# Second layer of a routed block: one product for the rounded rows and their rest, and the last logits ahead of the units

### What does this kernel compute?

```python
def ffn(x, weight, scale, expert_masks, router_w):       # x is normalised
    probs = softmax(einsum('bsd,ed->bse', x, router_w))
    top1_w, top1_idx = max(probs), argmax(probs)
    w_scaled = clip(round(weight / 0.5), -1, 1) * scale[:, None]
    for e, mask_e in enumerate(expert_masks):             # 32 experts
        y = einsum('bsi,oi->bso', x, w_scaled * mask_e)
        out = where(top1_idx == e, y * top1_w, out)
    return out

x = x + 0.5 * ffn(layernorm(x), ...)
x = x + attn(layernorm(x), ...)                           # gates, a decaying sum along the sequence
x = x + 0.5 * ffn(layernorm(x), ...)
```

### What does the change do?

In the second layer a unit's transposed rows go into one tile, for each expert of a tile 64 columns of rounded rows and 64 of their rest, without zeros. One product per expert and half of the inputs (8 in a unit instead of 16) gives both parts' results, the rounded rows' on partitions 0 to 63 and the rest's on 64 to 127. A unit's results fill two banks of PSUM; VectorE copies one and ScalarE the other, unscaled, into one of four slots. Two sends of 256 KB put the parts side by side into rows of 2 KB. GpSimd gathers rows of 2 KB, and VectorE adds the two parts, scales the sum and adds it to x. GpSimd's writing of zeros goes. The last group's transposes and logits now stand ahead of all units, and only unit 0's product stands ahead of its ranks. The code for tokens beyond an expert's 64 rows, which these inputs do not enter, is changed to match and left out here.

```diff
 # ScalarE: rounding, and half of the results
-                    act.wait_ge(zeroed, 2)
-                    act.copy(own_halves(xw_hi, b), XT[b][:, :].rearrange("p (m h c) -> p m h c", h=2, c=PW)).then_inc(xt_out, 1)
+                    act.copy(xw[:, b, :, :, 0, :], XT[b][:, :].rearrange("p (m e c) -> p m e c", e=WAVES, c=PW)).then_inc(xt_out, 1)
+            def copy_results(q):
+                i = q % SLOTS
+                if q >= SLOTS:
+                    act.wait_ge(y_sent[i], sent(1, i, q // SLOTS))
+                act.wait_ge(y_full, PAIRS + q + 1)
+                act.copy(yp[:, i, WAVES:2 * WAVES, :], OP[q % 2][1][:, :].rearrange("p (e d) -> p e d", e=WAVES)
+                         ).then_inc(y_copied, 1)
...
-            for q in range(FIRST_UNITS):
-                round_rows(1, q)
             copy_T_ffn(1, 3)
-            round_rows(1, FIRST_UNITS)
-            exponentials(1)
-            for q in range(FIRST_UNITS + 1, PAIRS):
-                round_rows(1, q)
+            round_rows(1, 0)
+            round_rows(1, 1)
+            for q in range(PAIRS):
+                copy_results(q)
+                if q == 0:
+                    exponentials(1)
+                if q + 2 < PAIRS:
+                    round_rows(1, q + 2)
 # VectorE: the rest, the other half of the results, the parts
-                    dve.tensor_tensor(own_halves(xw_lo, b), XT[b][:, :].rearrange("p (m h c) -> p m h c", h=2, c=PW),
-                                      own_halves(xw_hi, b), ALU.subtract).then_inc(xt_lo, 1)
+                    dve.tensor_tensor(xw[:, b, :, :, 1, :], XT[b][:, :].rearrange("p (m e c) -> p m e c", e=WAVES, c=PW),
+                                      xw[:, b, :, :, 0, :], ALU.subtract).then_inc(xt_lo, 1)
+            def copy_results(q):
+                i = q % SLOTS
+                if q >= SLOTS:
+                    dve.wait_ge(y_sent[i], sent(1, i, q // SLOTS))
+                dve.wait_ge(y_full, PAIRS + q + 1)
+                dve.tensor_copy(yp[:, i, 0:WAVES, :], OP[q % 2][0][:, :].rearrange("p (e d) -> p e d", e=WAVES)
+                                ).then_inc(y_out, 1)
+            def join_parts(t):
+                y = y_back(1, t)
+                dve.wait_ge(taken[t], 2 * 16)
+                dve.tensor_tensor(y[:, 0:D], y[:, 0:D], y[:, D:2 * D], ALU.add).then_inc(joined, 1)
+            def scale_parts(t):
+                y = y_back(1, t)
+                dve.wait_ge(joined, t + 1)
+                dve.tensor_tensor(y[:, 0:D], y[:, 0:D], scale_b[:, :], ALU.mult).then_inc(rescaled, 1)
+            def add_result(t):
+                dve.wait_ge(rescaled, t + 1)
+                add_ffn(1, t, out_done)
...
-            units(0, FIRST_UNITS - 1)
+            low_rows(1, 0)
             choose(1, 3)
-            units(FIRST_UNITS - 1, FIRST_UNITS)
+            low_rows(1, 1)
             number(1, 3)
...
-            for t in range(TILES):
-                add_ffn(1, t, out_done)
+            for t in range(WAVE_TILES + 2):
+                if t < WAVE_TILES:
+                    join_parts(t)
+                if 0 < t <= WAVE_TILES:
+                    scale_parts(t - 1)
+                if t > 1:
+                    add_result(t - 2)
+            for t in range(WAVE_TILES, TILES):
+                join_parts(t)
+                scale_parts(t)
+                add_result(t)
 # TensorE
-                    for s in range(2):
-                        for h in range(2):
+                    for m in range(2):
+                        for e in range(WAVES):
                             for k in range(KC):
-                                at = ((s * KC + k) * 2 + h) * P
-                                for n, part in enumerate((halves(xw_hi), halves(xw_lo))):
-                                    ins = pe.matmul(O[b][:, s * D:(s + 1) * D], part[:, b, at:at + P],
-                                                    w_exp[:, (2 * (2 * q + s) + h) % E, k, :],
-                                                    start=(h == 0 and k == 0 and n == 0),
-                                                    stop=(h == 1 and k == KC - 1 and n == 1))
+                                ins = pe.matmul(OP[b][m][:, e * D:(e + 1) * D],
+                                                xw[:, b, m * KC + k, e].rearrange("p h c -> p (h c)"),
+                                                w_exp[:, (WAVES * (2 * q + m) + e) % E, k, :],
+                                                start=(k == 0), stop=(k == KC - 1))
...
             ranks_before(1, 2)
+            transpose_ffn(1, 3)
             ranks(1, 2)
+            logits(3)
+            rows_transposes(1, 0)
+            rows_transposes(1, 1)
+            ranks_before(1, 3)
             pe.wait_ge(x2_done, 2 * GROUPS)
-            units(0, FIRST_UNITS - 1)
-            transpose_ffn(1, 3)
-            logits(3)
-            units(FIRST_UNITS - 1, FIRST_UNITS)
-            ranks_before(1, 3)
+            product(1, 0)
+            pe.wait_ge(st_done, KC * GROUPS)
             ranks(1, 3)
             counts(1)
-            units(FIRST_UNITS, PAIRS)
+            units(1, PAIRS)
 # SyncE: sends and loads
+            def send_parts(q):
+                i, v = q % SLOTS, 2 * WAVES * q
+                sp.wait_ge(y_out, PAIRS + q + 1)
+                sp.wait_ge(y_copied, q + 1)
+                for h in range(2):
+                    sp.dma_start(yp_half[:, v:v + 2 * WAVES, h * D:(h + 1) * D], yp[h * PW:(h + 1) * PW, i]
+                                 ).then_inc(y_sent[i], 16)
+            def units():
+                for q in range(PAIRS):
+                    send_parts(q)
+                    if q == HALF * WAVES - 1:
                         scattered_wave(sp, 1)
-                        load_rows(L, WAVE_CHUNKS)
-                        load_rows(L, WAVE_CHUNKS + 1)
-                    if L == 1 and 1 < c < WAVE_CHUNKS:
-                        load_rows(L, WAVE_CHUNKS + c)
+                        for c in range(WAVES):
+                            load_rows(1, WAVE_CHUNKS + c)
+                    elif q % HALF == HALF - 1 and HALF * WAVES < q < WAVE_UNITS:
+                        load_rows(1, WAVE_CHUNKS + q // HALF)
 # GpSimd: gathers
-                pool.indirect_dma_start(yt[L][:, t, :], None, ys_dram,
+                rows = E * P if L == 0 or t >= WAVE_TILES else E * PW
+                pool.indirect_dma_start(y_back(L, t), None, (ys_dram if L == 0 else yp_dram)[0:rows, :],
                                         bass.IndirectOffsetOnAxis(ap=row[:, t:t + 1], axis=0),
-                                        bounds_check=LAST_ROW, oob_is_err=False).then_inc(done, 16)
+                                        bounds_check=rows - 1, oob_is_err=False).then_inc(done, 16)
```

More of the change, by code:

```diff
@@ L25 @@
 TEST_TURN = 5
-FIRST_UNITS = 2
 FLAG_TURN = 11
@@ L64, in macaron_block @@
     xs_tiles = xs_dram.rearrange("(e p) d -> p e d", p=P)
+    yp_dram = nc.dram_tensor("result_parts", (E * P, 2 * D), F32, kind="Internal").ap()
     ys_tiles = ys_dram.rearrange("(e p) d -> p e d", p=P)
     xs_half = xs_dram.rearrange("(v p) d -> p v d", p=PW)
-    ys_half = ys_dram.rearrange("(v p) d -> p v d", p=PW)
+    yp_half = yp_dram.rearrange("(v p) d -> p v d", p=PW)
     out_rows = out.rearrange("b s d -> (b s) d").rearrange("(t p) d -> p t d", p=P)
@@ L98, in macaron_block @@
         xfT = sb("xfT", [P, KC, GT])
+        with nc.sbuf_tensor("yp", [P, SLOTS, 2 * WAVES, D], F32) as yp:
+            pass
         xa_hi = sb("xa_hi", [P, 2, KC, GT], F32R)
@@ L109, in macaron_block, with y_back @@
         lgT = work[0:E, :, 0, :]
[L111 to L122, removed]
+        back = [work[:, :, :, :].rearrange("p a k t -> p (a k t)").rearrange("p (t d) -> p t d", d=2 * D),
+                ring[:, :, :].rearrange("p t d -> p (t d)").rearrange("p (t d) -> p t d", d=2 * D)]
+        def y_back(L, t):
+            return ring[:, t, :] if L == 0 else back[t // WAVE_TILES][:, t % WAVE_TILES, :]
         w_raw = work[:, 0:2].rearrange("p a k t -> p (a k t)").rearrange("p (w k d) -> p w k d", w=4, k=KC)
@@ L126, in macaron_block @@
         xs_hi, xs_lo = (tile[:, 0].rearrange("p k t -> p (k t)").rearrange("p (b c) -> p b c", b=2) for tile in (xa_hi, xa_lo))
-        xw_hi = sb("xw_hi", [P, 2, KC, GT], F32R)
-        xw_lo = sb("xw_lo", [P, 2, KC, GT], F32R)
+        xw = sb("xw", [P, 2, 2 * KC, WAVES, 2, PW], F32R)
         one = load[:, :, :, :].rearrange("p b k t -> p (b k t)")
@@ L133, in macaron_block @@
         x_one, y_one = (one[:, KC * (P + 2 * D) + i * D:KC * (P + 2 * D) + (i + 1) * D] for i in range(2))
+        y_rest = one[:, KC * (P + 2 * D) + 2 * D:KC * (P + 2 * D) + 3 * D]
+        y_parts = one[:, KC * (P + 2 * D) + D:KC * (P + 2 * D) + 3 * D]
         w_nat = sb("w_nat", [P, KC, D])
@@ L179, in macaron_block @@
         O = [psum("O0"), psum("O1")]
+        OP = [O, PJ[1:]]
         RT = psum("RT")
@@ L187, in macaron_block @@
```

(146 more changed lines are left out.)

### Where does the old version spend its time?

How to read it: one execution, slowest core, us unless ns; L and a number is a source line. 1 busy time by engine, 2 the same in 40 slices (tenths; PEclk the granted TensorE clock), 3 DMA queues, 4 the chain that set the end, 5 groups by cost and what they waited for, 6 DMA issues and landing times.

```text
span 239.8 us, 3172 instructions
## 1 busy us (share of the span) xinstructions
PE 160.7 (67%) x1022; PEld 134.5 (56%) x1022; DVE 158.7 (66%) x412; ACT 88.2 (37%) x147; POOL 83.2 (35%) x87
## 2 busy tenths in 40 slices
PE   3996410089769300699999998888588999994000
PEld 2542300079659300378888887675488999994000
DVE  5838888747898806679997776566436755566331
ACT  2775397413924100555645335205413212220000
POOL 1675777000000047783101011443250600570470
PEclk9999555559999955579999999799659999999555
DMA  6999998499985513321000000214720487766664
GB/s 193 331 428 327 421 424 366 146 382 410 378 298 175 178 36 98 88 82 49 0 4 0 0 0 3 88 45 142 251 89 4 153 289 245 228 202 205 217 180 126
DMA packets 26754, 43.64 MB, mean 182 GB/s; under 512 B 2288, under 2 KB 22896, under 8 KB 25072
## 3 DMA queue, kind: packets, MB, share of 16 engines
q1 hardware_dynamic: 23664, 35.04, 40.8%
q0 software_dynamic: 3072, 8.39, 11.0%
HBM read 24.55 MB, written 18.87 MB: 181 GB/s over the span
## 4 chain that ended last, share of the span: by engine, by line
PE 44%; issue 14%; DVE 12%; POOL 12%; DMA 12%; ACT 3%; POOLq 2%; SPq 0%; DVEq 0%; ACTq 0%
PE O L1096 6%; POOL rows_by_expert L387 6%; PE O L1107 6%; PE PV L1163 5%; PE PG L1163 5%; PE PQ L1163 5%; PE XT L1082 4%; DMA ring<-rows_by_expert 4%; POOL work L391 3%; PE O L1176 3%; PE XT L998 2%; DMA rows_by_expert<-xf,row 2%; PE XT L974 2%; POOL ring L391 2%; DVE xa_lo L766 2%
## 5 line engine op out<-in xcount | busy, mean ns | idle before, releaser
L387 POOL DMA_INDIRECT rows_by_expert<-xf,row x32 | 31.6, 988 | 33.6 <-DVE row L695 25.5
L1107 PE MATMUL O<-w_exp,xw_hi 128*128 128x256 f32 x128 | 33.1, 298 | 1.3 <-DVE xw_lo L768 1.3
L1082 PE MATMUL XT<-ident,ring 128*128 128x128 f32 x128 | 21.3, 297 | 17.8 <-DMA ring<-rows_by_expert 17.8
L391 POOL DMA_INDIRECT ring<-results_by_expert,row x16 | 16.3, 1019 | 48.8 <-issue 48.8
L1107 PE MATMUL O<-w_exp,xw_lo 128*128 128x256 f32 x128 | 31.7, 287 | 0.0
L782 DVE TENSOR_TENSOR xf<-O,scale_b 128x512 f32<-128x512 f32 x32 | 22.0, 687 | 14.4 <-PE O L1107 12.1
L1082 PEld LDWEIGHTS XT<-ident,ring 128*128 128x128 f32 x128 | 16.4, 154 | 18.1 <-DMA ring<-rows_by_expert 18.1
L1107 PEld LDWEIGHTS O<-w_exp,xw_hi 128*128 128x128 f32 x128 | 25.2, 197 | 1.8 <-DVE xw_lo L768 1.7
L384 POOL TENSOR_TENSOR rstd<-var_eps,neg_half 128x4 f32<-128x4 f32 x12 | 12.4, 1032 | 39.8 <-DVE var_eps L655 39.7
L391 POOL DMA_INDIRECT work<-results_by_expert,row x16 | 16.2, 1014 | 26.4 <-DMA results_by_expert<-xf 14.1
L1107 PEld LDWEIGHTS O<-w_exp,xw_lo 128*128 128x128 f32 x128 | 25.3, 198 | 0.0
(11 more groups left out here) (130 smaller groups left out, 345.5 us busy)
## 6 DMA issues: line engine op xcount, KB each, us to landing
w_mask<-in_masks_T SPq DMA_DIRECT2D x8, 1024.0 KB, 22.4
ring<-rows_by_expert SPq DMA_DIRECT2D x16, 512.0 KB, 6.0
results_by_expert<-xf SPq DMA_DIRECT2D x14, 512.0 KB, 4.1
rows_by_expert<-w_mask SPq DMA_DIRECT2D x4, 1024.0 KB, 12.7
xt<-in_x SPq DMA_DIRECT2D x4, 512.0 KB, 5.9
out_x<-xt SPq DMA_DIRECT2D x8, 256.0 KB, 2.5
work<-in_att_w SPq DMA_DIRECT2D x1, 1024.0 KB, 12.7
results_by_expert<-xf SPq DMA_DIRECT2D x4, 256.0 KB, 2.2
```

Of the source, the lines that this page charges most:

```text
L387: pool.indirect_dma_start(xs_dram, bass.IndirectOffsetOnAxis(ap=row[:, t:t + 1], axis=0), xf[:, t, :], None, bounds_check=LAST_ROW, oob_is ...
L391: pool.indirect_dma_start(yt[L][:, t, :], None, ys_dram, bass.IndirectOffsetOnAxis(ap=row[:, t:t + 1], axis=0), bounds_check=LAST_ROW, oob ...
L1082: ins = pe.transpose(XT[b][:, at:at + P], xs[:, 2 * m + s, k * P:(k + 1) * P], ident[:, :])
L1107: ins = pe.matmul(O[b][:, s * D:(s + 1) * D], part[:, b, at:at + P], w_exp[:, (2 * (2 * q + s) + h) % E, k, :], start=(h == 0 and k == 0 a ...
```

### How long did it take before?

| | before |
|---|---|
| time, median of 3 runs | 242.51 us (242.26 to 242.7) |
| profiled execution, its own time | 241.5 us |
| its span in the trace | 239.8 us |
| PE busy | 160.7 us (67%) |
| DVE busy | 158.7 us (66%) |
| ACT busy | 88.2 us (37%) |
| POOL busy | 83.2 us (35%) |
| DMA moved | 43.64 MB, mean 182 GB/s |

### Did it help?

The kernel now needs 2.8% more time.

The changed kernel is slower: 249.52 us (median of four, 247.88 to 251.88) against 242.38 us, a ratio of 1.0282 (95% interval 1.0233 to 1.0331). The profiled execution took 250.15 us with a span of 248.4 us, 8.6 us more than before.

A forecast was written before the change was run, and what follows sets the result against it. Transfers were taken to bound the end: 10.5 MB, last results near 217.5 instead of 221.76 us. 4.3 us less 1.3 us of tail saves 3 us, some more by overlapping sends: 238.5 us, range 231.5 to 243.5 us.

The forecast's parts named there:

- the traffic: Second layer's units: each sends 0.52 MB, not 0.26, and first gathers double; last results sent near 217.5 us instead of 221.76 us.
- Computation: Second layer's later units: 1.6 us each with hand-overs instead of 2.28 us; nine would end near 208 us, not 219 us.
- the transfers would set the end: From 188 us on: 10.5 MB of rows, results and first gathers at 330 to 380 GB/s, until 216 to 220 us.
- the new order brings the second wave's rows 5 us sooner: Before the units: last row numbers near 181 us, not 185.87; rows scattered near 188 us, loaded some 5 us sooner.
- The tail: After the last results: eight last gathers keep 18 us; adding and scaling the parts put about 1.3 us behind the last.
- The sum itself: Whole kernel: last results 4.3 us sooner, less 1.3 us of longer tail, saves 3 us.
- sends that overlap better: Second layer's sends: some more saving on top of the 3 us, with no size of its own given.
- The rival named in the prediction: Second layer's units stall on sends until 223 us, longer tail, 245 us in all; slower given a chance of 0.20.

### Why was the prediction wrong?

The prediction was 238.5 us with 231.5 to 243.5 us, faster with a chance of 0.72; the kernel took 249.52 us instead of 242.38 us.

The step of the forecast that failed is the traffic: it had the last results sent by 217.5 us, and they were sent at 227.1 us. The main cause of the loss is that the second layer sends its results twice, for the rounded rows and for their rest, 0.52 MB a unit instead of 0.26 MB, through DMA engines that this fills. With the rest's results not sent, and everything computed as in the changed kernel, it took 240.6 us: 8.9 us less, and 0.6% below the kernel before.

- *Computation, right for a unit.* Some 1.6 us a unit were forecast instead of 2.28 us. With eight result slots, where no copy waits for a send, VectorE's copies of seven successive units start between 204.77 and 214.19 us, 1.57 us apart. The end by computation alone, forecast near 208 us, was some 214 us there, as the second wave's rows came late. And that the copies were done 6.2 us sooner than with four slots did not bring the last send forward: 249.96 us.
- *That the transfers would set the end, right in kind, mis-sized: the term that failed.* The forecast had 10.5 MB to move from 188 us on, at 330 to 380 GB/s, until 216 to 220 us. From 188 to 227 us 12.37 MB moved, at 317 GB/s with the engines nearly full. The volume is the greater error: 1.9 MB, 6 us at that rate. The forecast took the results of four units to be gone by 188 us, but in the new order the first product started at 178.2 us (174.45 us before), at half clock, the first send was issued at 182.9 us, and 28 of the 32 sends were issued after 188 us: two units more, 1.0 MB. The rest is sends and scattered rows still under way at 188 us, and the first outputs. The rate gave the rest of the time: 10.5 MB at 317 GB/s are 33 us instead of the 28 to 32 us. The forecast's 330 GB/s is the rate of the sends' and loads' queue alone, and its 380 GB/s is in none of the rows it names. The profile of the kernel before has the gathers' queue too, 2.62 MB in 18.7% of the same 50 us; both queues together give 10.59 MB in 67.1%, 316 GB/s, which is the rate measured after the change.
- *That the new order brings the second wave's rows 5 us sooner, wrong at its last step.* The rows were numbered at 181.45 us instead of 185.87 us, as forecast. But SyncE loads them only behind the sends of the fourth unit. That unit's results were copied at 190.38 us, its sends were issued until 192.06 us, and SyncE then found the rows scattered (the scatters landed after 4.3 us instead of 2.4 us, but SyncE did not wait for them). The load took 5.98 us, against 5.08 us, and landed at 198.08 us instead of 198.20 us. As units were now shorter, TensorE had run out of rows by then: it waited 5.9 us for them and came back at half clock (0.50 from 195 to 200 us). Nor had that landing cost the kernel before much: TensorE waited only 0.7 us for rows there. The new order alone, put into the kernel before, gave 240.52 us against 241.9 us.
- *The tail, 1.3 us forecast, 3.1 us measured.* Adding and scaling were counted, the transfers were not. From the last send found to the end it took 21.1 us instead of 18.0 us. A last gather of 2 KB rows needed 6.0 us to land instead of 3.3 us, and join, scale and add on VectorE take 1.3 to 1.4 us a tile, as long as GpSimd's step of 1.3 us from one gather to the next, so nothing is caught up. In the two chains of waits the landing is 2.7 us longer, but no run parts the two causes: with 1 KB gathers and half of the sends the two executions compared took 235.81 and 237.84 us, against 239.84 to 241.63 us with 2 KB gathers and half of the sends, and smaller gathers also lighten the traffic while units run.

The sum itself left 3 us of gain, 239.5 us; the last microsecond to 238.5 us was put down to sends that overlap better, for which no row stands. The rival named in the prediction, four slots and doubled traffic that stall units on sends until 223 us, 245 us in all, was right about the traffic and the stalls and still 4.5 us too short; but the slots were not what held the end, as eight of them gave 249.96 us.

It was not the number of pieces: with the same bytes in pieces of 4 KB instead of 1 KB the kernel took 248.82 us. Why halving the sends did not pay more is seen in the trace of that run: without the rest's results, but with gathers of 2 KB, the transfers are still busy for 86% of 185 to 220 us. Even in the kernel before they were busy for 68% of it, so with the traffic of before those 35 us could have shrunk to no less than some 24 us (an estimate from that share), whatever TensorE does.

### What carries over to other kernels?

Before a sum that TensorE makes in PSUM is sent to DRAM as two terms instead, set the price of the traffic against the products saved: here 128 products fewer saved some 10 us of TensorE's busy time in 185 to 220 us (8.0 us over the whole span) and cost 4.2 MB of sends and 2.1 MB of gathers on engines that were already 68% busy there. Before speeding up the engine that sets the pace, divide the bytes of the stage by the rate that its transfers reach when full; the stage cannot become shorter than that. Take that rate from all queues together. And count the bytes from the moment at which they can first be sent, not from an even spread.

### What did the runs show of the hardware?

- With the DMA engines full, issuing itself takes longer: SyncE's sends of 256 KB took 0.60 to 1.88 us each to issue, median 0.92 us, in the changed kernel (97% busy in 185 to 220 us). With half of these sends made (86%) the same send took 0.60 us in the median. A load that stands behind sends in that queue is then late twice: it was issued 1.7 us after the last copy it stood behind, and landed after 5.98 us, against 5.08 us.
- Full engines moved this mix of 1 KB and 2 KB rows at 312 GB/s over 42 us; pieces of 4 KB for the sends raised it to 331 GB/s.
- TensorE's 5.9 us without rows cost it more than the wait: in 195 to 200 us, in which it was busy for 1.9 us, the granted clock was 0.50, and half a unit's products took 0.85 us right after, against 0.47 to 0.49 us at the full clock.
